# Output projection moved from the tiles of the last stage to the heads of the attention stage

**Profile.** How to read it: one execution, slowest core, us unless ns; L and a number is a source line. 1 busy time by engine, 2 the same in 40 slices (tenths; PEclk the granted TensorE clock), 3 DMA queues, 4 the chain that set the end, 5 groups by cost and what they waited for, 6 DMA issues and landing times.

```text
span 3254.0 us, 49640 instructions
## 1 busy us (share of the span) xinstructions
PE 3147.8 (97%) x16552; PEld 1458.0 (45%) x16552; DVE 2548.2 (78%) x3750; ACT 1142.3 (35%) x1588; POOL 1565.2 (48%) x1420
## 2 busy tenths in 40 slices
PE   7999999799999999999999999999999999999998
PEld 3543454333333333333455555555555555555554
DVE  4658966566666666666799999889999998899995
ACT  6863333366666666666211111111111111111111
POOL 3432214356666666664544444444444444444442
PEclk9999999899999999999999999999999999999999
DMA  6758849854333333324100011000000000110000
GB/s 237 279 177 255 219 136 250 206 174 142 84 104 106 86 116 93 86 77 127 41 30 30 29 32 32 29 32 29 29 29 29 32 32 29 30 31 29 29 20 17
DMA packets 238230, 290.81 MB, mean 89 GB/s; under 512 B 94648, under 2 KB 150328, under 8 KB 237384
## 3 DMA queue, kind: packets, MB, share of 16 engines
q1 hardware_dynamic: 221768, 283.07, 29.3%
q0 software_dynamic: 16384, 6.76, 1.0%
HBM read 169.36 MB, written 111.70 MB: 86 GB/s over the span
## 4 chain that ended last, share of the span: by engine, by line
PE 74%; ACT 2%; DVE 2%; issue 1%; POOL 1%; DMA 0%; SPq 0%; ACTq 0%; POOLq 0%; DVEq 0%
PE bank L1625 12%; PE pair L2158 9%; PE pair L2159 9%; PE pair L2160 9%; PE pair L1614 7%; PE pair L1576 5%; PE bank L2181 4%; PE bank L2182 4%; PE bank L2180 4%; ACT shared L1517 2%; PE pair L2137 2%; PE pair L2138 2%; PE pair L2139 2%; PE bank L2170 1%; PE pair L2170 1%
## 5 line engine op out<-in xcount | busy, mean ns | idle before, releaser
L1412 DVE TENSOR_REDUCE top<-pair 128x1 f32<-128x1024 f32 x378 | 451.2, 1221 | 216.9 <-PE pair L1576 216.9
L1517 ACT ACTIVATE shared<-pair,p_bias 128x820 f32<-128x820 f32 x512 | 483.6, 945 | 371.8 <-PE pair L1614 371.7
L2158 PE MATMUL pair<-gu,xT_hi 128*128 128x512 f16 (+1 forms) x1536 | 555.8, 362 | 4.2 <-DVE bridge L1919 2.2
L2160 PE MATMUL pair<-gu,xT_lo 128*128 128x512 f16 (+1 forms) x1536 | 555.6, 362 | 0.0
L2159 PE MATMUL pair<-gu,xT_hi 128*128 128x512 f16 (+1 forms) x1536 | 555.6, 362 | 0.0
L1625 PE MATMUL bank<-shared,bridge 128*33 128x410 f32 x2048 | 403.7, 515 | 0.0
L455 POOL DMA_INDIRECT q_sel<-q_d,chosen x256 | 247.5, 967 | 96.6 <-issue 80.5
L1614 PE MATMUL pair<-q_exp,bridge 98*128 98x410 f16 x1024 | 267.7, 343 | 25.8 <-ACT shared L1517 25.3
L1373 POOL DMA_INDIRECT o_d<-o_rows,chosen x256 | 250.8, 980 | 81.5 <-issue 64.2
L2180 PE MATMUL bank<-dn,bridge 128*128 128x512 f16 x704 | 268.3, 381 | 0.0
L2181 PE MATMUL bank<-dn,bridge 128*128 128x512 f16 x704 | 268.3, 381 | 0.0
(11 more groups left out here) (270 smaller groups left out, 6005.5 us busy)
## 6 DMA issues: line engine op xcount, KB each, us to landing
bridge<-k_d SPq DMA_DIRECT2D x384, 128.0 KB
v_d<-v SPq DMA_DIRECT2D x16, 1056.0 KB, 10.0
bridge<-v_d SPq DMA_DIRECT2D x64, 264.0 KB, 2.8
x<-in_x SPq DMA_DIRECT2D x16, 1024.0 KB, 8.7
q_d<-q SPq DMA_DIRECT2D x16, 1024.0 KB, 4.3
a_in<-o_d SPq DMA_DIRECT2D x64, 256.0 KB, 2.6
f_x<-in_x SPq DMA_DIRECT2D x64, 256.0 KB, 2.6
out<-shared SPq DMA_DIRECT2D x64, 256.0 KB, 2.0
```

Source lines behind the costliest of these rows:

```text
L1412: ve.tensor_reduce(top[:, t, half:half + 1], ps[:, :, :].rearrange("p a n -> p (a n)"), AX.X, ALU.max, negate=True).then_inc(max_done, 1)
L1517: act.activation(p32[k % PB][:, :, :], ps_exp[:, :, 0:NQ], ACT.Exp, bias=con["p_bias"][:, 0:1], scale=scale).then_inc(p_done, 1)
L2158: pe.matmul(o, xT_hi[:, c, :], w_hi[:, c, c0:c0 + n], start=c == 0, stop=False)
L2160: last = pe.matmul(o, xT_lo[:, c, :], w_hi[:, c, c0:c0 + n], start=False, stop=c == KC - 1)
```

**Starting point.**

| what | value |
|---|---|
| median of three runs | 3261.14 us (3256.53 to 3262.77) |
| profiled execution | 3255.91 us, span 3254.0 us |
| TensorE busy over the span | 3147.8 us (97%) |
| VectorE busy | 2548.2 us (78%) |
| ScalarE busy | 1142.3 us (35%) |
| GpSimd busy | 1565.2 us (48%) |
| heads in the stretch 800 to 1400 us | 42 |
| tiles in the stretch 1700 to 3100 us | 54 |
| DMA, mean over the span | 89 GB/s |

**Reference program.**

```python
B, L, D = x.shape                        # 4, 2048, 512; H = 16, hd = 32
top_u = max(1, L // 5)                   # 409
_, top_idx = jax.lax.top_k(query_norms, top_u)
Q_sel = jnp.take_along_axis(Q, top_idx[:, :, None], axis=1)
attn = jax.nn.softmax(jnp.einsum('bud,bld->bul', Q_sel, K) * scale, axis=-1)
out_sel = jnp.einsum('bul,bld->bud', attn, V)
out_full = jnp.zeros((BH, L, hd)).at[jnp.arange(BH)[:, None], top_idx].set(out_sel)
out = out_full.reshape(B, H, L, hd).transpose(0, 2, 1, 3).reshape(B, L, D)
a = out @ Wo.T + bo
...
x = x + ga * a
h = _layernorm(x) * (1 + cb) + sb
hid = silu(fp4_linear(h, w_gate)) * fp4_linear(h, w_up)      # 512 -> 1408, input quantised
x = x + gb * fp4_linear(hid, w_down)                         # 1408 -> 512, input quantised
```

**Patch.** The projection with Wo is done per head, on the 409 chosen rows alone: the divided rows get their bias, are split in high and low parts stacked to 96 rows, turned back, and multiplied by the head's 32 rows of Wo (high, high, low, one matmul of 512 columns for each 128 rows). ScalarE takes the rows out, and an indirect DMA adds them to rows of 512 numbers in DRAM, which are filled with `bo` beforehand. The scatters of a head wait for those of the head before. The last stage loads the projected rows ready. In its quantisation, one operation goes to ScalarE, tiny operations change form, the input of the next tile is turned after the first part of the down product, and its low half is taken amid the hidden rows' quantisation. The down weights are loaded once all scatters are done, since their space holds the rows before.

```diff
@@ attend, sync
-                        sp.dma_start(o_blocks[b + 1, j // 2], zeros[:, :]...)
+                        sp.dma_start(o_blocks[b + 1, j // 2], bo[:, :]...)
+                    load_bv(i)
+                    if i >= 1:
+                        load_wo(i - 1)
@@ attend, gpsimd: scatter(h)
-                    pool.tensor_tensor(o_rows_of[u][:, :, :], ..., early["bv"]..., ALU.add).then_inc(o_biased, 1)
...
-                        pool.indirect_dma_start(o_rows, bass.IndirectOffsetOnAxis(ap=con["chosen"][0:n, t, h:h + 1], axis=0),
-                                                o_rows_of[u][0:n, t, :], None).then_inc(o_stored[u], 16)
+                        pool.wait_ge(o_taken, h * QT + t + 1)
+                        if t == 0:
+                            for k in range(QT):
+                                need(pool, o_stored[k], 16 * h)
+                        pool.indirect_dma_start(o_rows, bass.IndirectOffsetOnAxis(ap=token[0:n, t, h:h + 1], axis=0),
+                                                o_tile[h % 2][t][0:n, :], None, compute_op=ALU.add).then_inc(o_stored[t], 16)
@@ attend, vector: divide(h), and take_back
+                    ve.tensor_tensor(o_div[:, :, :], o_div[:, :, :], bv_head[u]..., ALU.add).then_inc(o_step, 1)
+                    ve.tensor_copy(o_split..., o_div...).then_inc(o_step, 1)
+                    ve.tensor_tensor(o_split[:, :, HD:2 * HD], o_div[:, :, :], o_split[:, :, 0:HD], ALU.subtract).then_inc(o_cut, 1)
+                    ve.tensor_copy(oT[u][:, :], bank[0:KROWS, 0:NQ]).then_inc(o_back_taken, 1)
@@ attend, scalar
+                def take_rows(h, u, t, bank):
+                    n = rows_of(t, TOP)
+                    act.wait_ge(o_proj, h * QT + t + 1)
+                    need(act, o_stored[t], h * 16 - 16)
+                    act.activation(o_tile[u][t][0:n, :], bank[0:n, :], ACT.Copy, scale=1.0 / (W_UP * O_UP)).then_inc(o_taken, 1)
@@ attend, tensor
+    PROJECT_AT = {5: (-2, 0, False), 7: (-2, 1, True), 1: (-3, 2, True), 3: (-3, 3, False)}
+                def turn_back(h, bank, taken):
+                    for t in range(QT):
+                        last = pe.matmul(bank[0:KROWS, t * P:t * P + n], o_split[0:n, t, :], con["ident16"][0:n, 0:n], ...)
+                def project(h, u, t, bank, loaded, taken):
+                    pe.matmul(bank[0:n, :], oT[u][:, t * P:t * P + n], wo_head[u][:, :], start=True, stop=True).then_inc(o_proj, 1)
@@ feed_forward, sync
                 load_vector(5, "gb")
+                for k in range(QT):
+                    sp.wait_ge(stored[k], 16 * BH)
+                for part in range(2):
+                    sp.dma_start(ffn["dn"][part][:, :, :], scratch["dn"][part]).then_inc(con["f_in"], 16)
@@ feed_forward, vector
-        ve.tensor_scalar(sc[:, :], am[:, :], 1.0 / 6.0, 1e-12, ALU.mult, ALU.max).then_inc(step, 1)
+        ve.scalar_tensor_tensor(out=sc[:, :], in0=am[:, :], scalar=1.0 / 6.0, in1=least[:, 0:nb], op0=ALU.mult,
+                                op1=ALU.max).then_inc(step, 1)
-        def low_of_a(t):
...
-        def take_attention(t):
...
+            ve.scalar_tensor_tensor(out=xn2[:, :], in0=mg2[:, :], scalar=ROUND, in1=xn2[:, :], op0=ALU.max, op1=ALU.add)
-            hidden_units(t)
+            hidden_units(t, (lambda: low_of_x(t + 1)) if has(t, 1) else None)
@@ feed_forward, scalar
-        def high_of_a(t):
...
+        def magic(t):
+            act.wait_ge(q2_step, t * QS + 5)
+            act.activation(mg2[:, :], mg2[:, :], ACT.Copy, scale=ROUND).then_inc(q2_step, 1)
@@ feed_forward, tensor
-        def turn_a(t, t4):
...
-        def attention_out(t):
...
-            turn_x(t)
+            if at(t, 1) or at(t, 2):
+                turn_x(t)
             for k, (c0, n) in enumerate(T2_CHUNKS):
+                if k == 1 and turn is not None:
+                    turn_x(turn)
-                down(t - 2)
+                down(t - 2, t + 1 if has(t, 1) else None)
```

More of the change, by code:

```diff
@@ L1260, in attend @@
         o_inv = m.sb("o_inv", [P, QT], F32)
-        o_rows_of = [m.sb(f"o_rows{u}", [P, QT, HD], F32) for u in range(2)]
+        o_div = m.sb("o_div", [P, QT, HD], F32)
+        o_split = m.sb("o_split", [P, QT, KROWS], F16)
+        oT = [m.sb(f"oT{u}", [KROWS, NQ], F16) for u in range(2)]
+        wo_head = [m.sb(f"wo_head{u}", [KROWS, D], F16) for u in range(2)]
+        token = m.sb("token", [P, QT, BH], U32)
+        bv_head = [m.sb(f"bv_head{u}", [P, HD], F32) for u in range(2)]
+        o_tile = [[part[:, 2 * t:2 * t + 2, :].rearrange("p c d -> p (c d)").bitcast(F32) for t in range(QT)]
+                  for part in ffn["dn"]]
         ps_max, ps_exp, ps_out, ps_misc = banks[0:2], *banks[2:5]
-        o_pad, zeros_set = keep.sem("o_pad"), keep.sem("o_zeros_set")
+        o_pad, token_set = keep.sem("o_pad"), keep.sem("token_set")
+        wo_in, bv_in = keep.sems("wo_in", 2), keep.sems("bv_in", 2)
+        o_cut, o_back, o_back_taken = keep.sem("o_cut"), keep.sem("o_back"), keep.sem("o_back_taken")
+        o_proj, o_taken = keep.sem("o_proj"), keep.sem("o_taken")
         km_in, ke_in, v_in = (early[k] for k in ("km_in", "ke_in", "v_in"))
@@ L1308, in _, with load_wo @@
                 f_front, f_run = then["sync"](sp, o_divided, o_stored)
+                def load_wo(h):
+                    need(sp, o_proj, (h - 1) * QT)
+                    c, at = h % H // QT, h % QT * HD
+                    for k, part in enumerate((0, 0, 1)):
+                        sp.dma_start(wo_head[h % 2][k * HD:(k + 1) * HD, :], wo[part][at:at + HD, c, :]).then_inc(wo_in[h % 2], 16)
                 def load_k_max(h, u):
@@ L1434, in queries_again, with take_back, divide @@
                     ve.tensor_copy(q_exp[u][0:KROWS, :], q_max[u][:, :]).then_inc(qexp_done, 1)
-                def divide(h, u, stored):
+                def take_back(h, u, bank):
+                    ve.wait_ge(o_back, h + 1)
+                    need(ve, o_proj, h * QT - QT)
+                    ve.tensor_copy(oT[u][:, :], bank[0:KROWS, 0:NQ]).then_inc(o_back_taken, 1)
+                def divide(h, u, bank, loaded):
                     ve.wait_ge(o_turned, h + 1)
-                    turned = ps_misc[:, 0:QT * OROWS].rearrange("p (t r) -> p t r", r=OROWS)
+                    turned = bank[:, 0:QT * OROWS].rearrange("p (t r) -> p t r", r=OROWS)
@@ new lines, in divide @@
+                    ve.wait_ge(bv_in[u], loaded)
+                    ve.tensor_tensor(o_div[:, :, :], o_div[:, :, :], bv_head[u][:, :].unsqueeze(1).to_broadcast([P, QT, HD]),
+                                     ALU.add).then_inc(o_step, 1)
+                    ve.wait_ge(o_step, h * 5 + 4)
+                    need(ve, o_back, h)
+                    ve.tensor_copy(o_split[:, :, :].rearrange("p t (k r) -> p t k r", k=3)[:, :, 0:3:2, :],
+                                   o_div[:, :, :].unsqueeze(2).to_broadcast([P, QT, 2, HD])).then_inc(o_step, 1)
@@ L1538, in slot @@
                             take_top(i + 1, 1 - u)
-                        if isinstance(i, int) and (i, k) in ((BH - 2, 4), (BH - 1, 0)):
-                            f_high_of_a(i - (BH - 2))
+                        if k in PROJECT_AT:
+                            d, t, misc = PROJECT_AT[k]
+                            if has(i, d):
+                                take_rows(i + d, (u + d) % 2, t, ps_misc if misc else ps_max[1 - u][:, 1, :])
                 def last():
+                    take_rows(BH - 3, 1, 2, ps_max[0][:, 0, :])
                     f_high_of_x(0)
                     take_output(BH - 1)
-                    f_high_of_a(2)
+                    take_rows(BH - 3, 1, 3, ps_misc)
+                    f_gate(0, 0)
+                    for t in range(QT):
+                        take_rows(BH - 2, 0, t, ps_misc if t % 2 else ps_max[0][:, 0, :])
+                    f_gate(0, 1)
+                    f_gate(0, 2)
+                    for t in range(QT):
+                        take_rows(BH - 1, 1, t, ps_misc if t % 2 else ps_max[0][:, 0, :])
                     f_run()
@@ L1559, in turn_queries @@
                         pe.wait_ge(rows_done, h - 1)
+                    if not isinstance(h, int) or h >= 5:
+                        pe.wait_ge(o_taken, (h - 5) * QT + 2)
                     for t in range(QT):
@@ L1571, in scores_for_max @@
                     need(pe, max_done, h * CH + c - 1)
+                    if c == 1 and (not isinstance(h, int) or h >= 4):
+                        pe.wait_ge(o_taken, (h - 4) * QT + 1)
                     ps = ps_max[(u + c) % 2]
@@ L1591, in gather_last @@
                         pe.wait_ge(qsel_done, h + 2)
+                    if not isinstance(h, int) or h >= 3:
+                        pe.wait_ge(o_back_taken, h - 2)
                     pe.matmul(ps_misc[0:HD, 0:4], same_row[:, :], by_group[:, :], start=True, stop=True).then_inc(top_gathered, 1)
@@ L1635, in turn_output, with project_in_turn @@
                     for t in range(QT):
```

(123 more changed lines are left out.)

195 lines of the change are left out of this document (92 added, 103 removed).

**Forecast.** The prediction took TensorE to bound both the heads and the last stage. It summed -194 + 20 + 68 + 20 + 12 = -74 us to 3187 us, range 3145 to 3240 us.

**Outcome.** New time over old: 1.054, so slower.

The changed kernel takes 3433.3 us in the median of 8 runs (3431.4 to 3439.5), the kernel before 3258.3 us in its 8; the ratio is 1.054 (95% interval 1.053 to 1.055). It is 5.4% slower. The profiled execution took 3440.74 us, 7 us over the median; its span is 3438.9 us.

A forecast was written before the change was run, and what follows sets the result against it.

The forecast's parts named there:

- TensorE's work leaves the last stage: Last stage: the output projection's twelve matmuls and four turns leave TensorE, 3.0 us a tile, 194 us over 64 tiles.
- VectorE stays under TensorE: Last stage: VectorE, at 23.4 us a tile, loses operations and keeps about 18.5 us, under TensorE's 22.9.
- I take 0.3 us a tile: Last stage: the turned input's chain, roughly 6.8 us against 6.5 us of TensorE work, costs 20 us in all.
- one way into the quantisation: Last stage: chain from the second gate product through silu, hidden, quantise and scale, roughly 6.8 us with waits.
- The heads: Heads: TensorE gains 1.1 us a head, 68 us; new waits of 0.3 us a head add 20 us.
- Between the stages: After the heads: the last heads' serial projections and scatters, and down weights loaded behind them, cost some 12 us.
- The way to slower that was named: Heads: four scatters landing in 18 us, not under 15, add 237 us; kernel near 3330 us; slower 0.13.

**Why the prediction was wrong.**

It forecast 3187 us (3145 to 3240) with a chance of 0.84 for faster; 3433 us were measured. **The main cause is the last stage.** The forecast had it 174 us shorter; it became 67 us longer (25.63 to 26.70 us a tile). There the changed kernel turns the next tile's input after the first third of the down product, 2.4 us a tile (104.6 us over 44 tiles) before that input is ready, and TensorE then runs for 3.4 us at half rate. With the turn and its low half alone put back to the tile's start, the changed kernel took 3276 us in place of 3433; of the 166 us between the two profiled executions 155 lie in the last stage. With the turn only moved 12 matmuls later in the down product it took 3296 us.

Point by point:

- **TensorE's work leaves the last stage: right, 3.0 us a tile.** A tile of 26.7 us less the mean wait at the turn of 2.4 us and 1.7 us of slow matmuls leaves 22.6 us of work. The forecast had 22.9, since it counted a tile of the kernel before as 25.9 us where the distance of the down evictions gives 25.63.
- **VectorE stays under TensorE: right, but its load was mis-sized.** Forecast 18.5 us a tile; measured 20.2 (529.6 us busy in 700 us, or 26.2 tiles). Of the difference some 1.6 us is the tiny operation below, which did not shrink.
- **"I take 0.3 us a tile" for the turn amid the down product: this is the step that failed.** The forecast set about 6.8 us of chain (silu, hidden product, quantisation, scaling) against 6.5 us of TensorE work. In the profiled tile the chain took about 9.4 us, from the start of the third gate product at 2416.6 us to the turn at 2426.0. The quantisation in it took 6.05 us, not 4.2, and waits took the rest. The trace of the kernel before had it already: there it ran from 2404.30 to 2410.33 us, 6.03 us.
- **Most of that gap is one tiny operation.** It is the one by which VectorE makes the 128x32 scales of the next input. The forecast counted its old 1.02 us mean as saved by its new form. That mean covers two calls, 0.2 us and 1.84 us, and the long one is long because GpSimd runs its 2.59 us scaling of the hidden rows beside it. The new form kept 1.84 us. With GpSimd's two scalings in the other order it took 0.19 us, and the kernel 3301 us in place of 3433. The Trainium skill, in "SBUF — State Buffer", section "Who interferes with whom", says that a VectorE instruction with two inputs in SBUF contends with a GpSimd instruction that reads SBUF, and that whichever comes second waits for the other to finish. The trace agrees: the operation, which in its new form has two such inputs, ends 0.05 us after GpSimd's. The old form, with one tensor input, was held just as long (1.83 us) and also ended 0.05 us after GpSimd's, so the wait does not need the second input.
- **The forecast followed one way into the quantisation and left out the other.** The quantisation also needs GpSimd's residual, normalised and modulated rows, and in GpSimd's fixed order these stand behind the down product's eviction. With the turn amid the down product this closes a loop: turn, 21 down matmuls, eviction, residual, normalisation, quantisation, turn, 27.6 us long in the profiled tile. The chain that ended last goes this way in 33 of 44 tiles, so that each wait and each slow matmul behind the turn comes back in the next tile. This is read from the trace; the runs that shorten the loop agree (9 matmuls behind the turn in place of 21: 24.50 us a tile; 1.65 us less in the tiny operation: 24.59; no slow matmuls: 25.09).
- **The clock was not in the forecast.** A wait of 2.4 us on average in each tile brought TensorE to its 1.2 GHz level for eight matmuls. With ten unused matmuls put into the wait the tile fell from 26.70 to 25.09 us and the kernel to 3331 us, so most of 1.6 us a tile is the clock's. The Trainium skill describes this in "TensorE: Matmul & The Clock Gate", section "HAM oscillation — how this bites in real kernels", as a fall paid again in every iteration of a loop; here it came in each tile, and the granted clock of the stage was 0.94. The gains of the runs told above overlap, since each of them also brought the granted clock back to 1.00.
- **Even without the wait the gain was over-counted.** The projection's matmuls had stood between the turn of the input and the next turn into the same bank. With them gone and the turn at its old place, TensorE stands 1.5 us for the input's low half to be taken out, and a tile takes 24.24 us, only 1.4 us less than before.
- **The heads: the sum was right, in part by luck.** Forecast 1.1 us of TensorE work and 0.3 us of new waits a head, 88 us; measured 91 us. But a projection holds TensorE for 0.32 us, not 0.215, and the turn back for 0.44 us, not 0.2: about 1.7 us a head. And the waits did not grow: TensorE's idle time fell from 15.2 to 0.4 us in 600, or by some 0.35 us a head, which the new work filled. These are estimates from the two traces; the two errors nearly cancel. With the projections cut to 64 of 512 columns the heads lost 46 of these 91 us, so that half of the time is columns of the projections; what the rest consists of was not tried.
- **Between the stages** 12 us were forecast and 21 measured. TensorE stands there 5.6 us for ScalarE's evictions of the last head's projections, and 4.4 and 5.2 us for the first tiles' inputs. This was read from the trace alone.
- **The way to slower that was named, 2 KB adding scatters slower than the heads, did not come.** TensorE stayed busy for 599.6 of 600 us in the heads. The DMA share rose from 0.34 to 0.72, and GpSimd waited for a scatter to land five times, 15.4 us in all.

So the change does not pay even with the turn put back: at 3276 us it is 0.56% (0.39 to 0.73%) slower than before, since there the heads and the passage after them cost 87 + 18 us and the last stage gives 88. The mended turn and the exchanged scalings were not run together, so what both give is open.

**What to carry to other kernels.**

When work is taken from a full engine, ask what its instructions were covering: a chain that ran beside them turns into a wait as soon as they go, and an instruction moved forward in a fixed order must be checked against the time at which each of its inputs is ready in the new schedule, with every operation at its measured size in that place. Ask too whether one of these inputs hangs on work that now stands behind the instruction: then the move closes a loop, and its length is the time of a pass. A mean over two calls can hide one that is long only by collision; look at single instructions before you count it as saved. A short wait that comes once in each pass of a TensorE loop can cost its own length and most of it again in slower matmuls (2.4 us and 1.7 us here).

**What the runs showed of the hardware.**

- Idle for 2.7 us in the profiled tile of 27 us, TensorE soon after ran eight matmuls at half rate, over 3.4 us. Idle for 1.47 us (scalings exchanged) or 1.51 us (turn at the tile's start), it did not slow down.
- A VectorE operation on 128x32 numbers took 0.19 us alone and 1.84 us beside a GpSimd operation of 2.59 us, and 1.83 us in the kernel before, where its form has one tensor input. The reverse is there too: in the changed kernel GpSimd's 128x512 product took 2.75 us beside a VectorE operation of 1.62 us with two inputs, and 1.27 us with the turn at the tile's start, where no such operation ran beside it; there it was GpSimd's next product that took 2.67 us beside the same VectorE operation.
- Adding scatters of 2 KB rows, 409 a head, kept up with 15.8 us a head, and with 15.1 us where the projections were narrow; the queue that carries them, and the gathers of the queries, took 12.3% of the 16 DMA engines' span for 57 MB.
